# A decoder layer on eight Trainium2 cores: the autocorrelation block rebuilt, its roots and casts put on GpSimd

## The chip, the cores and the metric

The kernel runs on the 8 NeuronCores of one Trainium2 chip. Every core takes 2 of the 16 sequences (128 rows of 512 numbers), and no core talks to another. The metric is the device time of one execution in microseconds (us), that of the slowest core. Engines are named PE (TensorE), DVE (VectorE), ACT (ScalarE), POOL (GpSimd) and SP (SyncE, which here only issues DMAs).

## The reference

Three blocks follow each other, each added to its input and normalised over the row. Cut to what matters:

```python
# 1. autocorrelation, x is [B, C=64, L=512]
f = rfft(x);  corr = irfft(f * conj(f))
weights, delay = top_k(corr, 6)
tmp = softmax(weights)
agg = sum_i x[(l + delay_i) % L] * tmp_i
x = layernorm(x + agg)
# 2. cross attention: hidden = concat(context, x), 16 heads of 96 in 4 groups
q = x @ Wq.T;  k, v = hidden @ Wk.T, hidden @ Wv.T
x = layernorm(x + softmax(q k / sqrt(96)) v @ Wo.T)
# 3. gated FFN; each weight is a quarter tiled 4 times, plus a rank-2 term
lin(x, w, a, b) = x @ tile(w, 4).T + 0.5 * x @ a.T @ b.T
x = layernorm(x + lin(silu(lin(x, w1..)) * lin(x, w3..), w2..))
```

## The kernel before

It is written engine by engine: each engine has its own program, in the order of the text, and semaphores join them. Nothing is scheduled by a planner, so an instruction that waits holds up all that is written behind it on its engine. SP issues nearly all loads, in the order of its text; they share the DMA engines.

**Autocorrelation.** `xT` (x turned, 4 blocks of 128) is folded on DVE into sums and differences. `spectrum` multiplies them with cosine and sine tables `DT` on PE (even and odd frequencies apart), ACT squares (`SQ`), two pairs of matmuls with `CT` give the correlation at lags 0 to 128, DVE mirrors it, finds the six largest (`max`, `match_replace`), and ACT takes the exponentials. The masked weights `WM` are folded to `WF`, turned by PE, sent through `spectrum` again and multiplied with the kept spectrum of x (`XS`) on DVE into `PR` (`prods_done`). The inverse (line 286) gives rows, which DVE adds, scaled by `rsum`, to `ROWSB`, loaded as `xN`. Ahead of that, ACT sums the row (line 528) and DVE takes twice its mean off (line 739, ahead of the products in DVE's text). Then come `bn_stats`, the variance, a root on ACT (line 483) with one Newton step on DVE (`rstd`), and in parallel PE turns the rows into `X1T`.

**Attention.** `project_t` multiplies `X1T` with `WQ`: its first two thirds ahead of the scale, which arrives as a diagonal `DG` times ones (line 364). Keys of the own rows follow. `context_values` (line 233) and `own_values` (lines 240 to 242) make the values; four groups of heads follow (score, softmax, turn, attend, project out). Products with `Wo`, `Wv` and the FFN weights are made of rounded halves: a high part (`WOH`, `W13H`, `WVH`, `BS`), which is a cast to fp32r, and a low part (`WOL`, `W13L`, `WVL`), which POOL makes by subtraction. `BS` is the low-rank table `b13` on 96 partitions.

**FFN.** PE runs `gate_up(0)`, the rank-2 product, `gate_up(1)`, half of `gate_up(2)`, and then waits for `bs_lo` and `ts_lo` before `low_rank(0)` (line 431). `TS` is scaled on DVE behind the root of the second norm. ACT's silu, DVE's product, POOL's `PA`, the turns and the down projection follow, and the last norm.

## Time and profile before

| | |
|---|---|
| time, median of 3 runs | 85.33 us (82.45 to 88.43) |
| profiled execution, slowest core | span 83.9 us (its own time is not listed apart; the median is 1.4 us over this span) |
| spans of the eight cores | 78.4 to 83.9 us |
| PE / weight loads / DVE / ACT / POOL busy | 83% / 71% / 59% / 58% / 45% |
| DMA | 14.75 MB, mean 176 GB/s, nearly all of it in the first 53 us |

Busy shares are means over stages with different limits: PE has one long gap near 20 us, and POOL's work lies almost whole between 24 and 63 us. Starts are counted from the span's start. The rows below are the longest waits, the chain and the instructions of single stages.

### The profile page before, as it was taken

To read this page: it belongs to the slowest core of one execution; us is meant where nothing else is said; L and a number is where in the kernel's file an instruction comes from. 1 tells how busy PE (TensorE), PEld (TensorE's weight loads), DVE (VectorE), ACT (ScalarE), POOL (GpSimd) and SP (SyncE) were. 2 spreads that over 40 slices of the span, in tenths; PEclk is the share of its full clock that TensorE was granted. 3 is DMA by queue.
4 is the path that set the end of the run, shared out by engine and by line. 5 is a ranking of instruction groups with operands and counts; after the bars stand their busy time and mean duration, and the time that the engine had idled before them with its cause. 6 is when DMAs were issued, how large, how long until landed. Compare 5 with 4: busy or idle time off the path is not lost.

```text
span 83.9 us, 1333 instructions; the slowest of 8 cores (78.4 to 83.9 us)
## 1 busy us (share of the span) xinstructions
...
## 2 busy tenths in 40 slices
...
GB/s 11 230 231 226 289 335 302 305 103 202 416 387 286 278 337 275 328 359 317 341 284 317 228 266 244 2 0 0 0 8 0 0 0 0 0 0 0 0 0 125
DMA packets 4029, 14.75 MB, mean 176 GB/s; under 512 B 428, under 2 KB 1580, under 8 KB 3756
## 3 DMA queue, kind: packets, MB, share of 16 engines
...
## 4 chain that ended last, share of the span: by engine, by line
PE 34%; DVE 25%; DMA 19%; ACT 8%; issue 5%; SPq 4%; DVEq 0%
DMA ROWSB<-in_xN 19%; PE bank L226 10%; PE bank L427 5%; PE bank L286 4%; SPq L172 4%; DVE OTL L829 4%; PE bank L308 3%; DVE PT L804 2%; DVE OTH L820 2%; DVE OTL L827 2%; ACT bank L570 2%; PE bank L249 2%; ACT WOH L552 2%; DVE PX L797 2%; PE bank L331 2%
## 5 line engine op out<-in xcount | busy, mean ns | idle before, releaser
L652 POOL TENSOR_TENSOR WOL<-WO,WOH 128x1536 fp32r<-128x1536 f32 x4 | 13.8, 3452 | 2.7 <-ACT WOH L552 2.4
L637 POOL TENSOR_TENSOR WKVR<-WKV,WVH 128x768 fp32r<-128x768 f32 x1 | 1.8, 1812 | 20.7 <-DVE PR L749 20.7
L487 ACT ACT_TABLE_LOAD x6 | 7.7, 1283 | 1.8 <-issue 1.8
L226 PE MATMUL bank<-XT,WQ 128*128 128x128 f32 x72 | 8.5, 275 | 0.0
L226 PEld LDWEIGHTS bank<-XT,WQ 128*128 128x128 f32 x72 | 8.3, 192 | 0.0
L664 POOL TENSOR_TENSOR PA<-Hb,A 128x344 f32<-128x344 f32 x3 | 3.6, 1226 | 8.5 <-DVE Hb L892 8.5
L286 PE MATMUL bank<-IT,PR 128*128 128x128 f32 (+1 forms) x12 | 3.8, 503 | 3.4 <-DVE PR L749 3.4
L656 POOL TENSOR_TENSOR W13L<-W,WKVR 128x688 fp32r<-128x688 f32 (+1 forms) x2 | 6.3, 3148 | 0.1
L331 PE MATMUL bank<-WOH,OTH 128*128 128x256 f32 x24 | 6.3, 298 | 0.0
L286 PEld LDWEIGHTS bank<-IT,PR 128*128 128x128 f32 x12 | 3.1, 331 | 4.4 <-issue 4.0
L647 POOL TENSOR_TENSOR BS<-B,BS 32x2752 fp32r<-32x2752 f32 x1 | 6.1, 6053 | 0.1
L552 ACT ACTIVATE WOH<-WO 128x1536 fp32r<-128x1536 f32 x4 | 5.9, 1485 | 0.1
L249 PE MATMUL bank<-BUSY 128*128 128x512 bf16 x14 | 4.8, 504 | 1.2 <-DVE BUSY L708 1.2
L331 PE MATMUL bank<-WOL,OTH 128*128 128x256 f32 x24 | 5.8, 279 | 0.0
L570 ACT ACTIVATE bank<-bank,nb 128x128 f32<-128x128 f32 x16 | 5.4, 337 | 0.6 <-DVE nb L789 0.5
L210 PE MATMUL bank<-FOLD,DT 128*128 128x128 f32 x16 | 3.5, 369 | 2.5 <-DMA DT<-in_fwd 2.0
L210 PEld LDWEIGHTS bank<-FOLD,DT 128*128 128x128 f32 x16 | 2.8, 258 | 3.7 <-issue 1.5
L331 PE MATMUL bank<-WOH,OTL 128*128 128x256 f32 x24 | 5.4, 286 | 0.1
L789 DVE TENSOR_REDUCE nb<-bank 128x4 f32<-128x512 f32 x4 | 2.8, 692 | 3.3 <-PE bank L308 3.3
L494 ACT ACTIVATE SQ<-bank 128x256 f32<-128x256 f32 x2 | 0.8, 384 | 6.7 <-PE bank L210 6.7
L331 PEld LDWEIGHTS bank<-WOH,OTH 128*128 128x128 f32 x24 | 4.2, 188 | 0.3 <-issue 0.2
L308 PE MATMUL bank<-KC,QC 96*128 96x128 f32 x32 | 4.4, 279 | 0.1
...
## 6 DMA issues: line engine op xcount, KB each, us to landing
...
```

The lines of the kernel that those rows point to most:

```text
L210: ins = pe.matmul(dst[:, im * ROWS:(im + 1) * ROWS], DT[:, kk, im * P:(im + 1) * P], src[:, kk, :], start=k == 0, stop=k == 1)
L226: ins = pe.matmul(dst[:, m * P:(m + 1) * P], wts[:, k, m * P:(m + 1) * P], act[:, k, :], start=i == 0, stop=i == KD - 1)
L249: pe.matmul(dst[:], BUSY[:, 0:P], BUSY[:], start=True, stop=True)
L286: ins = pe.matmul(dst[:, 0:c.stop - c.start], PR[:, part, im, :], IT[:, 2 * part + im, c], start=im == 0, stop=im == 1)
L308: ins = pe.matmul(s_b[v % 2][:, u * P:(u + 1) * P], q, KC[0:HD, v, 2 * b:2 * b + 2].rearrange("p a b -> p (a b)"), start=True, stop=True)
L331: return pe.matmul(wo_acc[n][:, 0:HALF], heads[:, v % 2, m, :], wts[:, v, m, n * HALF:(n + 1) * HALF], start=start, stop=stop)
L487: act.activation(junk[:, n, :], epsb[:], func)
L552: act.activation(WOH[:, v], WO[:, v], ACT.Copy).then_inc(wo_hi, 1)
L570: ins = act.activation(s_b[v % 2][:, u * P:(u + 1) * P], s_b[v % 2][:, u * P:(u + 1) * P], ACT.Exp, bias=nb[:, v % 2, u:u + 1], accum_out= ...
L647: pool.tensor_tensor(BS[LG:2 * LG], B13[LG:2 * LG], BS[LG:2 * LG].bitcast(F32), ALU.subtract).then_inc(bs_lo, 1)
L652: pool.tensor_tensor(WOL[:, v], WO[:, v], WOH[:, v].bitcast(F32), ALU.subtract).then_inc(wo_lo, 1)
L656: pool.tensor_tensor(W13L[:, q], W13[:, q], W13H[:, q].bitcast(F32), ALU.subtract).then_inc(w13_lo, 1)
```

## The change

The even frequencies keep two matmul passes per block; the odd ones use frequencies 4g+1, so that real and imaginary part share tables (`odd_spectrum`). x is no longer loaded as rows: the sum of the six exponentials is added to lag 0 of the weights, so that the spectrum's product already holds x times that sum plus the aggregate. The row mean is dropped by setting frequency 0 to nothing. The scale of the whole no longer matters, since the norm follows; the variance comes from the squared products (`powers`) through four matmuls of one column (Parseval). The inverse has table and product exchanged, so it gives `X1T` directly; the rows are made later by four transposes of `X1N`. All three roots become one POOL instruction (`pow` with -0.5). The casts of `wv` and `b13` move from ACT to POOL, `context_values` moves behind the keys of the own rows, and `b13` is loaded and worked on later. `keep_spectrum` (not in the excerpt) makes the kept spectrum of x in 3 copies a part, in place of `XS` made in 2. Four tables shrink or join (`fwd`, `inv` from 512 to 448 KB, `ctab` with `eye` and a few constants), and `xN` (256 KB) goes.

```diff
             load("wk", WK, wkT)
             load("wv", WV, wvT)
-            load("inv", IT[:], inv)
-            load("xN", ROWSB[:], xN)
-            sp.wait_ge(b13_cleared, 1)
-            for j in range(3):
-                load("b13", B13[LG * j:LG * j + 2 * R], b13)
+            load("inv_even", IT[:, 0:4], inv_even)
+            load("inv_odd", IT[:, 4:7], inv_odd)
...
             for v in range(KV):
                 load(f"wo{v}", WO[:, v], woT[v])
+            sp.wait_ge(b13_cleared, 1)
+            for j in range(3):
+                load("b13", B13[LG * j:LG * j + 2 * R], b13)
             load("a13", A13[:], a13)
...
-            pe.wait_ge(loaded["wv"], 16)
-            context_values(range(0, 2))
-            pe.wait_ge(loaded["eye"], 16)
             for part in range(2):
...
                 turn_pair(part, WF, wt_ps, (2 * part, 2 * part + 1))
-            for part, read in ((0, wt_act), (1, wt_dve)):
-                pe.wait_ge(read, 1)
-                spectrum(wspec[part], WT, wspec_ps, part)
-            context_values(range(2, 3))
-            pe.wait_ge(loaded["inv"], 16)
-            pe.wait_ge(kc_out, 2)
...
+            pe.wait_ge(wt_act, 1)
+            even_spectrum(wspec[0], WT, wspec_ps)
+            pe.wait_ge(wt_dve, 1)
+            odd_spectrum(wspec[1], WT, wspec_ps)
...
+            pe.wait_ge(prods_done, 1)
+            for half in range(2):
                 for im in range(2):
...
+                    ins = pe.matmul(even_b[:, half * ROWS:(half + 1) * ROWS], IT[:, 2 * half + im], PR[:, 0, im, :], start=im == 0, stop=im == 1)
+            ins.then_inc(inv_ps, 1)
...
+            pe.wait_ge(prods_done, 2)
+            pe.matmul(odd_b[:, 0:2 * ROWS], IT[:, 4], PR[:, 1].rearrange("p k r -> p (k r)"), start=True, stop=False)
+            pe.matmul(odd_b[:, ROWS:2 * ROWS], IT[:, 5], PR[:, 1, 0, :], start=False, stop=False)
+            pe.matmul(odd_b[:, 0:ROWS], IT[:, 6], PR[:, 1, 1, :], start=False, stop=True).then_inc(inv_ps, 1)
...
+            for i, col in enumerate((0, 1, 2, 2)):
+                pe.wait_ge(powers, 1 + i // 2)
+                ins = pe.matmul(var_b[:, 0:1], SQ[:, i, :], POWER[:, col:col + 1], start=i == 0, stop=i == 3)
+            ins.then_inc(var_ps, 1)
...
             project_t(q_b[0], WQ[:, 0], X1T, q_ps, range(2, CH))
+            pe.wait_ge(kc_out, 2)
             project_t(kproj, WK, X1N, kx_ps, range(CH), x1n_out)
+            pe.wait_ge(loaded["wv"], 16)
+            context_values(range(KD))
+            for k in range(KD):
+                ins = pe.transpose(x1r_b[:, k * P:(k + 1) * P], X1N[:, k, :], EYE)
+            ins.then_inc(x1r_ps, 1)
+            score(0)
+            queries(1)
             pe.wait_ge(vc_out, 1)
             pe.wait_ge(wv_hi, 1)
-            pe.wait_ge(wv_lo, 2)
+            pe.wait_ge(wv_lo, 1)
             pe.wait_ge(x1_hi, 1)
             pe.wait_ge(x1_lo, 1)
-            own_values(range(0, 2))
-            score(0)
-            queries(1)
-            own_values(range(2, KD))
+            own_values(range(KD))
...
+            act.wait_ge(wt_ps, 1)
+            act.activation(WT[:, 0:2, :], turned[0][:, 0:HALF].rearrange("p (k r) -> p k r", k=2), ACT.Copy).then_inc(wt_act, 1)
             act.wait_ge(kc_ps, 1)
             heads_out(lambda p, m: KCC[p, m], kproj, kc_out)
-            act.wait_ge(wt_ps, 1)
-            act.activation(WT[:, 0:2, :], turned[0][:, 0:HALF].rearrange("p (k r) -> p k r", k=2), ACT.Copy).then_inc(wt_act, 1)
-            act.wait_ge(loaded["xN"], 16)
-            act.activation(XN2[:], ROWSB[:], ACT.Copy, scale=-2.0 / D, accum_out=nm2[:]).then_inc(mean_ready, 1)
...
-            act.wait_ge(loaded["wv"], 16)
-            act.activation(WVH, WV, ACT.Copy).then_inc(wv_hi, 1)
-            act.wait_ge(loaded["b13"], 3 * 16)
-            act.activation(BS[0:3 * LG], B13[0:3 * LG], ACT.Copy).then_inc(bs_hi, 1)
-            for part in range(2):
-                act.wait_ge(x1_ps, part + 1)
-                act.activation(X1T[:, part::2, :], turned[part][:, 0:HALF].rearrange("p (k r) -> p k r", k=2), ACT.Copy).then_inc(x1t_out, 1)
-            root(0)
-            act.wait_ge(vc_ps, 2)
-            for b in range(BC):
-                ins = act.activation(VB[S * (1 - b):S * (2 - b), b, :], vproj[S * b:S * (b + 1), 0:KV * HD], ACT.Copy)
-            ins.then_inc(vc_out, 1)
-            load_table(2, ACT.Exp)
+            act.wait_ge(prods_done, 1)
+            act.activation(SQ[:, 0:2, :], PR[:, 0], ACT.Square).then_inc(powers, 1)
+            act.wait_ge(inv_ps, 1)
+            act.activation(GS[:], even_b[:, 0:HALF].rearrange("p (k r) -> p k r", k=2), ACT.Copy).then_inc(even_out, 1)
+            act.wait_ge(prods_done, 2)
+            act.activation(SQ[:, 2:4, :], PR[:, 1], ACT.Square).then_inc(powers, 1)
+            act.wait_ge(var_ps, 1)
+            act.activation(vh[:, 0, :], var_b[:, 0:1], ACT.Copy).then_inc(var_out, 1)
...
+            act.wait_ge(vc_ps, 1)
+            for b in range(BC):
...
+            def root(n):
+                pool.tensor_tensor(RSTD[:, n, :], vh[:, n, :], MINUS_HALF, ALU.pow).then_inc(rooted, 1)
+            pool.wait_ge(loaded["wv"], 16)
+            pool.tensor_copy(WVH, WV).then_inc(wv_hi, 1)
             pool.wait_ge(wv_hi, 1)
-            pool.wait_ge(prods_done, 2)
-            pool.wait_ge(vc_ps, 1)
-            pool.tensor_tensor(WVL[:, 0:2], WV[:, 0:2], WVH[:, 0:2].bitcast(F32), ALU.subtract).then_inc(wv_lo, 1)
...
+            pool.wait_ge(loaded["consts"], 16)
+            pool.wait_ge(var_out, 1)
+            root(0)
+            pool.tensor_tensor(WVL[:], WV, WVH.bitcast(F32), ALU.subtract).then_inc(wv_lo, 1)
             pool.wait_ge(x1_hi, 1)
...
             pool.tensor_tensor(X1L[:], X1N[:], X1H[:].bitcast(F32), ALU.subtract).then_inc(x1_lo, 1)
-            pool.wait_ge(x1_lo, 1)
-            pool.wait_ge(bs_hi, 1)
...
             for v in range(KV):
                 pool.wait_ge(wo_hi, v + 1)
-                pool.wait_ge(wo_lo if v else bs_lo, max(v, 1))
                 pool.tensor_tensor(WOL[:, v], WO[:, v], WOH[:, v].bitcast(F32), ALU.subtract).then_inc(wo_lo, 1)
...
                 pool.tensor_tensor(W13L[:, q], W13[:, q], W13H[:, q].bitcast(F32), ALU.subtract).then_inc(w13_lo, 1)
+            pool.wait_ge(loaded["b13"], 3 * 16)
+            pool.tensor_copy(BS[0:3 * LG], B13[0:3 * LG]).then_inc(bs_hi, 1)
+            pool.wait_ge(bs_hi, 1)
+            pool.tensor_tensor(BS[LG:2 * LG], B13[LG:2 * LG], BS[LG:2 * LG].bitcast(F32), ALU.subtract).then_inc(bs_lo, 1)
+            pool.wait_ge(bs_lo, 1)
+            pool.wait_ge(measured, 1)
+            root(1)
             pool.wait_ge(loaded["a2"], 16)
-            pool.wait_ge(w13_lo, 2)
...
+            pool.wait_ge(measured, 2)
+            root(2)
...
-                dve.bn_aggr(mv[:, n, :], st6[:, n].rearrange("p a b -> p (a b)")).then_inc(measured, 1)
-                dve.wait_ge(measured, n + 1)
-                mark(dve.tensor_scalar(vh[:], mv[:, n, 1:2], EPS, -0.5, ALU.add, ALU.mult))
...
-                dve.wait_ge(rooted, n + 1)
-                link(dve.reciprocal(y0[:], sd[:, n, :]))
-                link(dve.scalar_tensor_tensor(out=y1[:], in0=y0[:], scalar=y0[:], in1=vh[:], op0=ALU.mult, op1=ALU.mult))
-                dve.scalar_tensor_tensor(out=RSTD[:, n, :], in0=y1[:], scalar=1.5, in1=y0[:], op0=ALU.add, op1=ALU.mult).then_inc(rstd_done, 1)
-                dve.wait_ge(rstd_done, (1, 2, 4)[n])
...
+                link(dve.bn_aggr(mv[:, n - 1, :], st6[:, n - 1].rearrange("p a b -> p (a b)")))
...
             link(dve.scalar_tensor_tensor(out=WM[:], in0=REP[:, 0:D], scalar=LOW, in1=E1[:], op0=ALU.is_le, op1=ALU.mult))
+            dve.wait_ge(sum6, 1)
+            link(dve.tensor_tensor(WM[:, 0:1], WM[:, 0:1], ssum[:], ALU.add))
             dve.tensor_tensor(WF[:, 0:HALF], WM[:, 0:HALF], WM[:, HALF:D], ALU.add).then_inc(wf_done, 1)
-            dve.tensor_tensor(WF[:, HALF:D], WM[:, 0:HALF], WM[:, HALF:D], ALU.subtract).then_inc(wf_done, 1)
-            dve.wait_ge(sum6, 1)
-            link(dve.reciprocal(rsum[:], ssum[:]))
-            link(dve.tensor_scalar(nrs[:], rsum[:], -1.0, None, ALU.mult))
...
-            dve.wait_ge(loaded["xN"], 16)
...
-            link(dve.tensor_scalar(ROWSB[:], ROWSB[:], nm2[:], None, ALU.add))
...
+                dve.wait_ge(xs_copied, 3 * (part + 1))
...
-                ws = wspec[part][:, 0:HALF].rearrange("p (b r) -> p b r", b=2)
-                mark(dve.tensor_tensor(PP[:, part, 0:2, :], ws, XS[:, part, 0:2, :], ALU.mult))
-                mark(dve.tensor_tensor(PP[:, part, 2:4, :], ws, XS[:, part, 1:3, :], ALU.mult))
-                settle()
-                mark(dve.tensor_tensor(PR[:, part, 0, :], PP[:, part, 0, :], PP[:, part, 1, :], ALU.add))
-                dve.tensor_tensor(PR[:, part, 1, :], PP[:, part, 2, :], PP[:, part, 3, :], ALU.subtract).then_inc(prods_done, 1)
...
-            link(dve.scalar_tensor_tensor(out=both, in0=inv_b[0][:, 0:HALF].unsqueeze(1).to_broadcast([P, 2, HALF]),
-                                          scalar=rsum[:], in1=both, op0=ALU.mult, op1=ALU.add))
...
-                measure(0, half)
-            aggregate(0)
-            rstd(0)
-            dve.wait_ge(loaded["eye"], 16)
-            dve.tensor_scalar(DG[:], EYE[:], RSTD[:, 0, :], None, ALU.mult).then_inc(diag_done, 1)
+                ws = wspec[part][:, 0:HALF].unsqueeze(1).to_broadcast([P, 2, HALF])
+                link(dve.tensor_tensor(PP[:, part].rearrange("p (a b) r -> p a (b r)", a=2), ws,
+                                       XS[:, part].rearrange("p (a b) r -> p a (b r)", a=2), ALU.mult))
+                pp = PP[:, part].rearrange("p (a b) r -> p a b r", a=2)
+                dve.tensor_tensor(PR[:, part], pp[:, :, 0], pp[:, :, 1], ALU.add).then_inc(prods_done, 1)
...
+            odd = odd_b[:, 0:HALF].rearrange("p (k r) -> p k r", k=2)
+            dve.tensor_tensor(X1T[:, 0::3], GS[:], odd, ALU.add).then_inc(x1t_out, 1)
+            dve.tensor_tensor(X1T[:, 2:0:-1], GS[:], odd, ALU.subtract).then_inc(x1t_out, 1)
+            dve.wait_ge(rooted, 1)
+            dve.wait_ge(loaded["consts"], 16)
+            dve.tensor_scalar(DG[:], EYE, RSTD[:, 0, :], None, ALU.mult).then_inc(diag_done, 1)
...
-            norm_rows(0)
...
```

Where instructions stand now is shown at two places. POOL, from the start to its last piece of work before the FFN's products, before (BS is the low-rank table, WKVR here holds the low part of `wv` and the high part of `w13`, ISA is a row with no operation of the kernel's text):

```order
L637 ISA
L637 TENSOR_TENSOR WKVR<-WKV,WVH 128x768 [waits prods_done,vc_ps,wv_hi,ones_set]
L640 TENSOR_TENSOR WKVR<-WKV,WVH 128x768 [waits vc_ps,wv_lo]
L643 TENSOR_TENSOR X1L<-XT,X1H 128x512 [waits wv_lo,x1_hi]
L647 TENSOR_TENSOR BS<-B,BS 32x2752 [waits bs_hi,x1_lo]
L652 TENSOR_TENSOR WOL<-WO,WOH 128x1536 [waits bs_lo,wo_hi]
L652 TENSOR_TENSOR WOL<-WO,WOH 128x1536 [waits wo_lo,wo_hi] x3
L656 TENSOR_TENSOR W13L<-W,WKVR 128x688 [waits wo_lo,w13_hi]
L656 TENSOR_TENSOR W13L<-W,WKVR 128x2064 [waits wo_lo,w13_hi]
```

and after the change, from the cast of `wv` on:

```order
L658 CAST WVH<-WKV 128x1536 [waits in_wv]
L655 ISA
L655 TENSOR_TENSOR RSTD<-vh,CONSTS 128x1 [waits var_out,in_consts,wv_hi]
L663 TENSOR_TENSOR WVL<-WKV,WVH 128x1536
L665 TENSOR_TENSOR X1L<-XT,X1H 128x512 [waits x1_hi]
L669 TENSOR_TENSOR WOL<-WO,WOH 128x1536 [waits wo_hi] x4
L672 TENSOR_TENSOR W13L<-W,WKVR 128x688 [waits w13_hi]
L672 TENSOR_TENSOR W13L<-W,WKVR 128x2064 [waits w13_hi]
L675 CAST BS<-B 96x2752 [waits in_b13]
L677 TENSOR_TENSOR BS<-B,BS 32x2752 [waits bs_hi]
L655 TENSOR_TENSOR RSTD<-vh,CONSTS 128x1 [waits measured,bs_lo]
```

The cast and the subtraction of `BS` stood ahead of all `WOL` (the cast on ACT) and now stand behind all `W13L`, and the second root stands behind them; `ISA` stood ahead of an idle engine's first subtraction and now stands behind a cast.

PE around the inverse and the first queries, before (WKV,CTX are the context's values):

```order
L286 MATMUL bank<-IT,PR 128x256 [waits prods_done,kc_out,in_inv]
L286 MATMUL bank<-IT,PR 128x256
L286 MATMUL bank<-IT,PR 128x128 [waits prods_done]
L286 MATMUL bank<-IT,PR 128x128
L286 MATMUL bank<-IT,PR 128x128 [waits prods_done]
L286 MATMUL bank<-IT,PR 128x128
L233 MATMUL bank<-WKV,CTX 128x384
L217 MATMUL bank<-EYE,ROWSB 128x128 [waits mixed]
L217 MATMUL bank<-EYE,ROWSB 128x128
L217 MATMUL bank<-EYE,ROWSB 128x128 [waits mixed]
L217 MATMUL bank<-EYE,ROWSB 128x128
L226 MATMUL bank<-X1T,WQ 128x128 [waits x1t_out,in_wq0]
```

and after, from the keys of the own rows on:

```order
L243 MATMUL bank<-XT,WKV 128x128 [waits x1n_out,kc_out]
L243 MATMUL bank<-XT,WKV 128x128
L243 MATMUL bank<-XT,WKV 128x128 [waits x1n_out]
L243 MATMUL bank<-XT,WKV 128x128 x9
L250 MATMUL bank<-WKV,CTX 128x384 [waits in_wv]
L250 MATMUL bank<-WKV,CTX 128x384 x3
L391 MATMUL bank<-CONSTS,XT 128x128 x4
L328 MATMUL bank<-KC,QC 128x128 [waits q_out,kx_out]
L328 MATMUL bank<-KC,QC 128x128 x3
L243 MATMUL bank<-XT,WQ 128x128 [waits in_wq1]
L243 MATMUL bank<-XT,WQ 128x128 x11
L257 MATMUL bank<-WVH,X1H 128x384 [waits x1_hi,wv_lo,x1_lo,wv_hi,vc_out]
```

The four context value products left the places where PE waited for the front and stand now, with four transposes, between the keys and the scores.

## Rows read from the trace of the kernel before

**Rows 1.** Cores: span and mean granted clock of three of the eight.

```profile
core 3: 78.9 us, clock 0.993
core 5: 83.9 us, clock 0.934
core 7: 78.4 us, clock 0.978
```

**Rows 2.** Chain that ended last, core 5, in order: start us, us, what.

```profile
4.50 15.71 DMA ROWSB<-in_xN
...
20.23 0.73 ACT XN L528 x2
...
23.01 3.75 PE bank L286 x12
...
29.03 2.02 PE bank L226 x16
```

**Rows 3.** The same chain on core 3, one row.

```profile
23.75 2.02 PE bank L226 x16
```

**Rows 4.** Timeline of PE, core 5: start, us, instruction, idle before and its end.

```profile
11.97 2.92 PE L226 MATMUL bank<-CTX,WKV 128*128 128x128 f32 x24 [0.17 <-DMA WKV<-in_wkT]
14.72 1.46 PE L233 MATMUL bank<-WKV,CTX 128*128 128x384 f32 x4
16.01 0.60 PE L217 MATMUL bank<-EYE,WF 128*128 128x128 f32 x4
...
18.75 0.81 PE L233 MATMUL bank<-WKV,CTX 128*128 128x384 f32 x2
...
69.75 0.79 PE L431 MATMUL bank<-BS,TS 96*128 96x344 f32 x4
```

**Rows 5.** Windows of core 5: busy by engine, granted clock, DMA share, GB/s.

```profile
22.00:24.00 2.00, 0.99 (x3) 0.85 (x4) 1.93 (x8) 1.99 (x4) 0.00 (x0) 0.50 1.00 412
...
28.00:30.00 2.00, 1.74 (x14) 1.49 (x12) 0.99 (x5) 1.46 (x5) 1.81 (x1) 0.87 0.98 307
...
30.00:55.00 25.00, 24.49 (x199) 23.10 (x198) 15.62 (x40) 21.02 (x61) 19.34 (x6) 1.00 0.84 268
```

**Rows 6.** Timeline of POOL, core 5.

```profile
0.89 2.39 POOL L628 MEMSET B<- 96x2752 f32 x1
...
24.29 1.81 POOL L637 TENSOR_TENSOR WKVR<-WKV,WVH 128x768 fp32r<-128x768 f32 x1 [20.75 <-DVE PR L749]
...
34.23 6.05 POOL L647 TENSOR_TENSOR BS<-B,BS 32x2752 fp32r<-32x2752 f32 x1
...
53.29 3.50 POOL L652 TENSOR_TENSOR WOL<-WO,WOH 128x1536 fp32r<-128x1536 f32 x1 [1.94 <-ACT WOH L552]
56.93 6.25 POOL L656 TENSOR_TENSOR W13L<-W,WKVR 128x688 fp32r<-128x688 f32 x2
```

**Rows 7.** Timeline of ACT, core 5.

```profile
29.09 0.29 ACT L483 ACTIVATE sd<-mv,epsb 128x1 f32<-128x1 f32 x1
...
51.73 1.48 ACT L552 ACTIVATE WOH<-WO 128x1536 fp32r<-128x1536 f32 x1
```

**Rows 8.** Timeline of DVE, core 5.

```profile
15.24 0.42 DVE L729 TENSOR_TENSOR WF<-WM 128x256 f32<-128x256 f32 x1
...
21.58 0.42 DVE L745 TENSOR_TENSOR PP<-bank,XS 128x256 f32<-128x256 f32 x1
...
22.58 0.28 DVE L749 TENSOR_TENSOR PR<-PP 128x128 f32<-128x128 f32 x1
...
68.60 0.15 DVE L875 TENSOR_SCALAR r<-RSTD 128x1 f32<-128x1 f32 x1
...
68.98 0.29 DVE L879 SCALAR_TENSOR_TENSOR TS<-bank,TS 32x128 fp32r<-32x128 f32 x1
...
79.74 0.21 DVE L688 BATCH_NORM_AGGREGATE mv<-st 128x2 f32<-128x12 f32 x1
...
80.96 0.73 DVE L705 TENSOR_SCALAR ROWSB<-ROWSB,mv,RSTD 128x256 f32<-128x256 f32 x2
```

More of the change, by code:

```diff
@@ L58, in dft_tables, with decoder_layer @@
     ci[0] = (-1.0) ** n
-    co = np.cos(2 * np.pi * np.outer(2 * g + 1, n) / D) * 2.0
-    co[:, LAGS - 1] = 0.0
-    corr = np.stack([ce, ci, co], 1) / D
-    return fwd.astype(np.float32), inv.astype(np.float32), corr.astype(np.float32)
-def decoder_layer(nc, xT, xN, ctxT, wkT, wvT, wqT, woT, w13, w2T, a13, b13, a2, b2, fwd, inv, ctab, eye, out):
+    cq = np.cos(2 * np.pi * np.outer(4 * g + 1, n) / D) * 2.0
+    cq[:, LAGS - 1] = 0.0
+    power = np.full((P, 3), 2.0 / D / D)
+    power[0, 0] = EPS / 4
+    power[0, 1] = 1.0 / D / D
+    consts = np.concatenate([ce / D, ci / D, cq / D, np.eye(P), power, np.full((P, 2), -0.5)], 1)
+    return tuple(a.astype(np.float32) for a in (fwd_even, fwd_odd, inv_even, inv_odd, consts))
+def decoder_layer(nc, xT, ctxT, wkT, wvT, wqT, woT, w13, w2T, a13, b13, a2, b2, fwd_even, fwd_odd, inv_even, inv_odd, consts, out):
     ctx = ExitStack()
@@ L252, in _ @@
             keep_busy(turned[0], 7)
-            for part in range(2):
-                pe.wait_ge(folded, part + 1)
-                spectrum(xspec[part], FOLD, spec_ps, part, ("fwd00", "fwd01") if part == 0 else ("fwd1", "fwd1"))
-            pe.wait_ge(loaded["ctab"], 16)
+            pe.wait_ge(folded, 1)
+            pe.wait_ge(loaded["fwd_even"], 16)
+            even_spectrum(xspec[0], FOLD, spec_ps)
+            pe.wait_ge(folded, 2)
+            pe.wait_ge(loaded["fwd_odd"], 16)
+            odd_spectrum(xspec[1], FOLD, spec_ps)
+            pe.wait_ge(loaded["consts"], 16)
             pe.wait_ge(squared, 1)
@@ L386, in _ @@
             score(3)
+            pe.wait_ge(x1r_out, 1)
             project_out(0, 0)
@@ L477, in _ @@
         def _(act):
-            act.dma_start(DT[:, 0:2, 0:P], fwd[:, 0:2, 0:P]).then_inc(loaded["fwd00"], 16)
-            act.dma_start(CT[:], ctab).then_inc(loaded["ctab"], 16)
-            def root(n):
-                act.wait_ge(measured, n + 1)
-                act.activation(sd[:, n, :], mv[:, n, 1:2], ACT.Sqrt, bias=epsb[:]).then_inc(rooted, 1)
             def load_table(n, func):
@@ L599, in _ @@
             act.activation(X2T[:], x2_b[:].rearrange("p (k r) -> p k r", k=KD), ACT.Copy).then_inc(x2t_out, 1)
-            root(1)
-            load_table(4, ACT.Silu)
             def sum_low(q):
@@ L618, in _ @@
             sum_low(2)
-            load_table(5, ACT.Sqrt)
-            root(2)
-            act.wait_ge(normed, 3)
+            act.wait_ge(normed, 2)
             act.dma_start(out[:, HALF:D], ROWSB[:, HALF:D]).then_inc(stored, 16)
```

207 lines of the change are left out of this document (101 added, 106 removed).

## The prediction, made before the changed kernel ran

> **What bounds the kernel now.** Read the spans of the cores first: they lie from 78.4 to 83.9 us, and the slowest, core 5, sets the time [rows 1]. Then its chain of waits: the early part is a load. `xN` is issued at 4.50 and takes 15.71 us to land, ACT's row sum starts at 20.23, the inverse at 23.01, and the first queries at 29.03 [rows 2]. On core 3 the same queries start at 23.75 [rows 3]: the outlier is this load, and what it does to PE. PE stood idle from about 19.6 to 23.0 and its granted clock fell to 0.50, the lower level of 1.2 GHz, until about 28.5 [rows 4, 5]. From 30 to 55 us PE is busy 24.49 of 25.00 us [rows 5], so work put there lengthens the run. Last, look at POOL, which has 2 us of slack here and there but a fixed chain at the end: the last `WOL` starts right behind ACT's last `WOH`, the two `W13L` take 6.25 us and end at 63.2, and then it is idle while PE reaches `low_rank(0)` at 69.75 [rows 4, 6, 7]. The sum below is made against this core's span of 83.9 us; the median of the runs lies 1.4 us higher, and I add that.
>
> **The front: minus 7.5 us on core 5.** About the same bytes stand ahead of `wk`, so the context's keys still start near 11.97 and end near 14.9 [rows 4]. The folded weights wait for one small extra add of some 0.15 us, against an odd spectrum that starts up to 1 us earlier since its table is smaller and ahead in the queue; I put the first half of `WF` at 15.2 (15.66 before) [rows 8]. With the context values gone the turn starts at 15.4, not 16.01; turns and spectra then take 2.74 us as now (16.01 to 18.75), the passes being of equal total width [rows 4]. Products go from four DVE operations to two: 1.28 us a part now (21.58 to 22.86) [rows 8], about 1.2 then, so the second part is ready at about 19.6. `xN`, its sum, the mean, five row updates, the statistics and the turn back are gone; in their place come the odd inverse (8 passes of 128 columns at 0.122, from 24 in 2.92 [rows 4]: 1.0 us) and one DVE add of 0.42 [rows 8]. PE starts the first queries at 21.5, where core 5 had 29.03 and core 3 had 23.75. The gaps of PE are all under 1 us by then, so its clock stays at the higher level. The variance goes beside this: four small matmuls, an ACT copy of one column like the 0.29 of the present root [rows 7], the power, `DG`. It is needed when two thirds of the queries are done, 2.0 us later [rows 2], and is ready about 1.1 us before that. No POOL power is in the trace: I bound it by 0.1 us and 1.81 (a two-input operation on 768 elements [rows 6]) and take 0.3, nearest to one-column work. At 1.81 the first root would cost 0.4.
>
> **The middle: plus 2.9 us.** Eight passes of context values (four take 1.29 us, 14.72 to 16.01 [rows 4]) are 2.6 us, and the four transposes 0.5. They leave gaps of the front and enter the stretch in which PE is full: 3.1 us, of which I let 0.2 vanish in PE's 0.5 us of idleness there [rows 5]. ACT's casts, table loads and copies that go were beside waits. Together, PE is ready for `low_rank(0)` at 69.75 - 7.5 + 2.9 = 65.15, and ACT's last `WOH`, which ends at 53.2 now [rows 7], ends at 48.6.
>
> **The end of POOL's queue: plus 6.5 us.** The last `WOL` takes 3.50, the `W13L` 6.25 [rows 6]: 48.6 + 3.5 + 6.3 = 58.4. Behind them stand now the cast of `BS`, its subtraction and the second root. The subtraction is 6.05 us [rows 6]. The cast has no row on POOL. From below it is bounded by the memset of the same 96x2752 tile, 2.39 us (0.87 ns an element), which reads nothing; above stands the two-input subtraction of as many elements, 6.05 us (2.20 ns) [rows 6]. I take 6.05, since that row also reads, and writes fp32r; nothing in the trace excludes more. So `bs_lo` comes at 70.5, the root at 70.8. DVE has `r4`, `TS` and its low part behind the root, 0.67 us (68.60 to 69.27) [rows 8] and some hand-overs, so `low_rank(0)` starts at 71.7: PE waits 6.5 us. All that stands behind it on PE waits too: the rest of gate and up, then silu, products, turns.
>
> The Trainium skill (GPSIMD Engine Reference, "Engine selection") says that one-input elementwise work on GpSimd runs roughly at line rate and only two-input work at half of VectorE's. The trace has a row of the second kind alone, 2.20 ns an element, and none of the first. By that rule the cast would be near the lower bound, and the sum 83.1 or 85.9, as in the second and third rival.
>
> **The clock: plus 2.8 us.** After 3.4 us of idleness PE ran at 0.50 from about 22 to 28.5, 5.5 us of it with work [rows 5] (the two windows between those shown read 0.50 too). A 6.5 us wait does the same at 65 us, and the 2.85 us of work up to the last silu, which is on the chain, takes about twice that.
>
> **The tail: minus 0.45 us.** From the aggregate's end at 79.95 to the last scaling at 80.96 are 1.0 us [rows 8]; one small DVE add, the power at 0.3 and two hand-overs are 0.55.
>
> **At nothing:** `b13` lands behind `wo3` but is wanted only at 58 us, with `w13`, which stands behind it in the queue, wanted before. The inverse tables stand where `inv` did, in fewer bytes, and are wanted from 18.5; uncovered, a late one costs its lateness. ACT's first `WOH` may wait a microsecond for `wo0`; the moved context values cover that.
>
> Sum: 83.9 - 7.5 + 2.9 + 6.5 + 2.8 - 0.45 = 88.15, plus 1.4: **89.6 us**.
>
> **Rivals.**
> First, the cast is slower than the two-input row, or other work of the queue is: each microsecond goes straight into the wait. At half as much again (9.1 us) the time is 92.6; range 91 to 96.
> Second, faster than before: the cast costs the memset's 2.39 us. PE then waits 2.9 us. If its clock stays high the span is 83.9 - 7.5 + 2.9 + 2.9 - 0.45 = 81.75, the time 83.1. It decides below a cast of about 2.9 us, with no fall of the clock. Against it: a memset reads nothing, and a fall after 3.4 us of idleness is on record.
> Third, the same cast with the clock falling: 83.1 + 2.8 = 85.9, range 84 to 87.
> Fourth, the first root comes late on top of the main case. `ISA` stands ahead of POOL's first two-input operation. Before, POOL was idle for 20.75 us ahead of that [rows 6], so it cost nothing whatever it took. Now it stands behind the cast of `wv` (`wv` is there by 14.7 [rows 4], 1536 elements at 2.20 ns end at 18.1), and the power behind it is wanted at 22. So it is free up to 4 to 5 us and from there adds one for one, with PE stopped after two thirds of the first queries and all of attention behind that. Its length lies between nothing and 20.75 us; if it loads something, 256 KB take 15.71 us in this crowd of loads [rows 2] and less takes less, so I take half of that, 7 to 8 us, and a delay of 3 us: 92.6, range 91 to 96. The same page of the Trainium skill ("Instruction dispatch") puts the first call of freshly loaded code at about 6 us, unseen in a profile; by that figure the delay would be 1 to 2 us.
>
> **How the numbers follow.** Main case 0.40 (88 to 91), first rival 0.18, second 0.07, third 0.17, fourth 0.18. About 2% is what a measurement of this kernel can tell from no change, that is 83.6 to 87.0 around the median: faster 0.07, same 0.17 and a little of the main case's lower edge, 0.19 together, slower 0.74. If the measured runs of before lie at their lower end, 82.45, the sign only gets firmer. The range leaves out the fastest case and the top of the first and fourth: 84 to 95.
>
> **What would show it.** First queries at 21 to 22 on all cores; context values of 2.6 us between keys and scores; the spread of the cores small; on POOL a cast of `BS` of 2.4, 6 or more us at about 58, and `low_rank(0)` at 70 or later, with the granted clock at 0.50 behind it. A first root later than 23 shows the fourth rival. I would be wrong if POOL's cast is cheap or its queue reaches it earlier than ACT's last `WOH` lets me think, or if the front is held by something else, such as a late table.

## The result, and the profile after

The changed kernel takes **96.61 us** (median of five runs, 96.08 to 99.97), the kernel before on the same chip 84.99 us (82.45 to 88.43). The ratio is 1.165, with a 95% interval of 1.141 to 1.189: slower by a sixth. The forecast was 89.6 us, range 84 to 95. The sign was right, the size and, as the trace shows, the main reason were not. In some executions a die shows a lower clock and takes longer, as cores 0 and 1 (0.83) do in this profile; so the rows of after are from core 7, and ratios with an interval leave such runs out, while medians take in all runs. The spans of before stand in [rows 1].

The spans of the changed kernel by core:

```profile
core 1: 94.8 us, clock 0.828
...
core 5: 90.1 us, clock 0.928
...
core 7: 92.9 us, clock 0.939
```

Every core is slower, not one: core 5, the outlier of before, by 6.2 us, the other seven by 11.5 to 15.1. Read POOL first, because the forecast did:

```profile
13.84 1.46 POOL L658 CAST WVH<-WKV 128x1536 fp32r<-128x1536 f32 x1 [2.58 <-DMA WKV<-in_wvT]
22.68 0.56 POOL L655 TENSOR_TENSOR RSTD<-vh,CONSTS 128x1 f32<-128x1 f32 x1 [7.38 <-ACT vh L557]
23.21 3.42 POOL L663 TENSOR_TENSOR WVL<-WKV,WVH 128x1536 fp32r<-128x1536 f32 x1
...
53.58 3.50 POOL L669 TENSOR_TENSOR WOL<-WO,WOH 128x1536 fp32r<-128x1536 f32 x1 [1.91 <-ACT WOH L566]
57.03 6.25 POOL L672 TENSOR_TENSOR W13L<-W,WKVR 128x688 fp32r<-128x688 f32 x2
63.23 2.47 POOL L675 CAST BS<-B 96x2752 fp32r<-96x2752 f32 x1
65.78 5.97 POOL L677 TENSOR_TENSOR BS<-B,BS 32x2752 fp32r<-32x2752 f32 x1
74.71 0.55 POOL L655 TENSOR_TENSOR RSTD<-vh,CONSTS 128x1 f32<-128x1 f32 x1 [2.96 <-DVE vh L713]
```

The cast of `BS` is cheap (2.47 us) and `bs_lo` is there at 71.75. Now VectorE, by its longest small instructions:

```profile
13.92 1.40 DVE L742 TENSOR_TENSOR WM<-WM,ssum 128x1 f32<-128x1 f32 x1
...
23.28 3.44 DVE L768 TENSOR_SCALAR DG<-CONSTS,RSTD 128x128 f32<-128x128 f32 x1 [0.90 <-POOL RSTD L655]
...
64.44 1.41 DVE L860 TENSOR_TENSOR XQ<-ROWSB 128x128 f32<-128x128 f32 x1
65.77 0.41 DVE L855 SCALAR_TENSOR_TENSOR ROWSB<-bank,ROWSB 128x256 f32<-128x256 f32 x1
...
66.36 5.54 DVE L860 TENSOR_TENSOR XQ<-ROWSB 128x128 f32<-128x128 f32 x1
71.94 0.35 DVE L864 SCALAR_TENSOR_TENSOR XC<-XQ,m 128x128 f32<-128x128 f32 x1
```

Before the change the same instructions, in the same shapes, took (core 5):

```profile
30.25 0.29 DVE L767 TENSOR_SCALAR DG<-EYE,RSTD 128x128 f32<-128x128 f32 x1
...
64.16 0.29 DVE L861 TENSOR_TENSOR XQ<-ROWSB 128x128 f32<-128x128 f32 x1
...
64.98 0.28 DVE L861 TENSOR_TENSOR XQ<-ROWSB 128x128 f32<-128x128 f32 x1
```

Lay the two lists side by side: `DG` ends at 26.72, `WVL` at 26.63; the first `XQ` ends at 65.85, the cast at 65.70; the second at 71.90, the subtraction at 71.75; the add to one column of `WM` at 15.32, the cast of `WVH` at 15.30. Each of the four stands still (it has started and does not end) until GpSimd is done. What reads a bank in between (L855, 65.77) takes its usual 0.41. PE waits behind two of them:

```profile
22.19 2.02 PE L243 MATMUL bank<-X1T,WQ 128*128 128x128 f32 x16
26.86 0.76 PE L384 MATMUL bank<-DG,ONES 128*128 128x128 f32 x2 [2.65 <-DVE DG L768]
...
32.35 2.75 PE L250 MATMUL bank<-WKV,CTX 128*128 128x384 f32 x8
34.94 0.60 PE L391 MATMUL bank<-CONSTS,XT 128*128 128x128 f32 x4
35.38 1.05 PE L328 MATMUL bank<-KC,QC 96*128 96x128 f32 x8
...
72.35 0.48 PE L440 MATMUL bank<-CONSTS,XC 128*128 128x128 f32 x1 [6.18 <-DVE XC L864]
...
78.85 0.80 PE L457 MATMUL bank<-BS,TS 96*128 96x344 f32 x4
```

`low_rank(0)`, the last of these rows (69.75 in [rows 4]), starts 7 us after `bs_lo`, and PE has no gap in front of it: the wait that the forecast was built on does not exist. The gap is ahead of `XC`, and the windows show its second price, the granted clock behind it (columns: window, its length, busy time of PE, PEld, DVE, ACT and POOL, granted clock, DMA share, GB/s):

```profile
28.00:30.00 2.00, 2.00 (x12) 2.00 (x11) 1.23 (x5) 0.63 (x1) 0.79 (x1) 0.50 0.99 356
...
70.00:72.00 2.00, 0.00 (x0) 0.00 (x0) 1.97 (x2) 0.00 (x0) 1.75 (x1) 0.81 0.00 0
...
74.00:76.00 2.00, 2.00 (x9) 1.99 (x9) 0.65 (x4) 0.82 (x2) 0.55 (x1) 0.50 0.00 0
```

At 0.50, the level of 1.2 GHz, PE does the first part of gate and up until 78. Not every core pays this price twice: behind the gap at `DG` the clock fell on cores 3, 5 and 7, and stayed at 1.00 on cores 2, 4 and 6, whose context's keys had run at the lower one.

### The profile page after: what moved, and what is told of

Read it like the earlier page. It is cut to its first block, busy times and chain, and to the rows that moved or that the text cites. A ratio compares the mean times of both kernels' runs of the same rounds, so it can differ in the third digit from the quotient of the medians.

```text
span 94.8 us, 1309 instructions; the slowest of 8 cores (90.1 to 94.8 us)
## 1 busy us (share of the span) xinstructions
PE 76.6 (81%) x463; PEld 67.7 (71%) x463; DVE 54.2 (57%) x123; ACT 38.6 (41%) x105; POOL 42.2 (45%) x26
## 4 chain that ended last, share of the span: by engine, by line
PE 61%; DVE 13%; DMA 9%; issue 8%; SPq 2%; ACT 2%; POOL 2%; POOLq 1%; DVEq 0%
PE bank L243 19%; PE bank L351 9%; DMA WKV<-in_wkT 9%; DVE XQ L860 6%; PE bank L453 6%; PE bank L328 5%; PE bank L346 4%; DVE DG L768 4%; PE bank L250 3%; PE bank L337 2%; SPq L188 2%; PE bank L467 2%; PE bank L457 2%; PE bank L222 1%; PE bank L301 1%
## 5 line engine op out<-in xcount | busy, mean ns | idle before, releaser
L243 PE MATMUL bank<-XT,WQ 128*128 128x128 f32 x72 | 10.1, 308 | 0.0
L243 PEld LDWEIGHTS bank<-XT,WQ 128*128 128x128 f32 x72 | 9.9, 223 | 0.0
L655 POOL TENSOR_TENSOR RSTD<-vh,CONSTS 128x1 f32<-128x1 f32 x3 | 1.7, 552 | 15.9 <-DVE vh L713 8.9
L243 PE MATMUL bank<-CTX,WKV 128*128 128x128 f32 x24 | 4.4, 362 | 2.8 <-DMA WKV<-in_wkT 2.8
L243 PEld LDWEIGHTS bank<-CTX,WKV 128*128 128x128 f32 x24 | 4.2, 275 | 3.0 <-issue 3.0
L860 DVE TENSOR_TENSOR XQ<-ROWSB 128x128 f32<-128x128 f32 x2 | 6.0, 2996 | 0.0
L686 POOL TENSOR_TENSOR PA<-Hb,A 128x344 f32<-128x344 f32 x3 | 2.7, 922 | 6.3 <-DVE Hb L890 5.8
L351 PEld LDWEIGHTS bank<-WOL,OTH 128*128 128x128 f32 x24 | 4.9, 220 | 0.1
L346 PE MATMUL bank<-PT,VB 128*96 128x256 f32 x16 | 4.9, 436 | 0.0
L328 PEld LDWEIGHTS bank<-KC,QC 96*128 96x128 f32 x32 | 4.6, 222 | 0.4 <-issue 0.4
```

The costliest lines, as they stand in the source:

```text
L243: ins = pe.matmul(dst[:, m * P:(m + 1) * P], wts[:, k, m * P:(m + 1) * P], act[:, k, :], start=i == 0, stop=i == KD - 1)
L328: ins = pe.matmul(s_b[v % 2][:, u * P:(u + 1) * P], q, KC[0:HD, v, 2 * b:2 * b + 2].rearrange("p a b -> p (a b)"), start=True, stop=True)
L346: ins = pe.matmul(pv_b[v][0:HD, b * 2 * P:(b + 1) * 2 * P], VB[:, b, v * HD:(v + 1) * HD], PT[:, v % 2, 2 * b:2 * b + 2, :].rearrange("p a ...
L351: return pe.matmul(wo_acc[n][:, 0:HALF], heads[:, v % 2, m, :], wts[:, v, m, n * HALF:(n + 1) * HALF], start=start, stop=stop)
L860: mark(dve.tensor_tensor(XQ[:, n, :], ROWSB[:, 2 * n * P:(2 * n + 1) * P], ROWSB[:, (2 * n + 1) * P:(2 * n + 2) * P], ALU.add))
```

## The experiments

Ratios compare with the kernel before, measured beside each run on the same chip; different runs can come from different chips.

**Theory A**: VectorE and GpSimd share a way into SBUF, and an instruction of VectorE that needs it stands until GpSimd's ends. **Theory B**: the end of GpSimd's queue, with `bs_lo` and the second root, sets the time, as forecast. **Theory C**: the context values and turns that were moved fill PE.

**Let DG go first.**

```
+ pool.wait_ge(diag_done, 1)
  pool.tensor_tensor(WVL[:], WV, WVH.bitcast(F32), ALU.subtract).then_inc(wv_lo, 1)
```

> The changed kernel, but GpSimd subtracts WVL only after the diagonal DG is made. Theory A (a VectorE instruction that reads SBUF with both its ports stands still while GpSimd works): DG takes 0.29 us, not 3.44, TensorE's first gap shrinks from 2.65 us to under 0.5, the clock does not fall there, and the kernel gains 3 to 4.5 us: 92 to 93.6. Theory B (the end of GpSimd's queue sets the time, by its ready time for BS and the second root): WVL is later by 0.3 us, nothing else: 96.6. Theory C (the moved context values and row turns fill TensorE): 96.6.

92.12 us (90.0 to 92.26), against 83.69 of before beside it. `DG` takes 0.29 us, and PE's gap of 2.65 us is gone. The cast and the `XQ` are as they were (1.40 and 5.55 us). Against the changed kernel's 96.61 that is 4.5 us from one added wait; B and C expected none. These two medians come from different sets of runs, but the rows give the same. PE again, core 7:

```profile
23.67 2.02 PE L243 MATMUL bank<-X1T,WQ 128*128 128x128 f32 x16
...
32.36 1.06 PE L328 MATMUL bank<-KC,QC 96*128 96x128 f32 x8
```

From the first queries to the first scores are 8.69 us here, and within 0.02 of that on all cores; in the changed kernel they are 13.19 on cores 3, 5 and 7, where the clock fell, and 11.57 or 11.58 on cores 2, 4 and 6, where it did not. So the held `DG` costs 4.5 us with the lower clock and 2.9 without.

**BS in GpSimd's gap.** The two instructions leave their place behind `W13L`, and the `b13` load stands ahead of `wq`.

```
  pool.tensor_tensor(X1L[:], ...)
+ pool.wait_ge(x1_lo, 1)
+ pool.wait_ge(loaded["b13"], 3 * 16)
+ pool.tensor_copy(BS[0:3 * LG], B13[0:3 * LG]).then_inc(bs_hi, 1)
+ pool.wait_ge(bs_hi, 1)
+ pool.tensor_tensor(BS[LG:2 * LG], ..., ALU.subtract).then_inc(bs_lo, 1)
```

> The changed kernel with b13 loaded ahead of wq and BS cast and subtracted on GpSimd right behind X1L, where VectorE's two-input work reads PSUM. Theory A: both XQ take 0.29 us (1.41 and 5.54 in the changed kernel), XC comes 6.3 us earlier, the clock stays high, another 2.4 us: about 88, range 86.5 to 89.5. The gap at DG stays 2.65 us. Theory B expects a gain as well, but only what low_rank(0) waited for bs_lo, which had been there for 7 us: 0. Theory C: 96.6.

89.08 us (87.45 to 90.27), 1.055 of before (1.040 to 1.070). Both `XQ` take 0.29 and 0.28 us. On core 3 `XC` comes at 64.83 and `low_rank(0)` at 69.29, 4.46 behind it, where core 7 of the changed kernel had 6.91. Moving the load is part of this edit; the next two runs free or block `XQ` without it.

**The same fault put into the kernel before.** One instruction is moved; the waits on `bs_lo` and `w13_lo` around it follow (not shown).

```
- pool.tensor_tensor(BS[LG:2 * LG], B13[LG:2 * LG], BS[LG:2 * LG].bitcast(F32), ALU.subtract).then_inc(bs_lo, 1)
  for v in range(KV):
...
      pool.tensor_tensor(W13L[:, q], W13[:, q], W13H[:, q].bitcast(F32), ALU.subtract).then_inc(w13_lo, 1)
+ pool.tensor_tensor(BS[LG:2 * LG], B13[LG:2 * LG], BS[LG:2 * LG].bitcast(F32), ALU.subtract).then_inc(bs_lo, 1)
```

> The kernel before, with one instruction moved: GpSimd's subtraction of BS stands behind the two W13L, not ahead of the first WOL. It then runs from about 63 to 69 us on the slowest core (58 to 64 on core 3), ready 0.5 us before low_rank(0) asks for it. Theory B and the plain reading of a queue: no change, 85.0. Theory A: the first XQ waits for its end, 4 to 5 us, and TensorE's clock falls behind the gap, 2 us more: 90 to 92.

89.94 us, 1.080 of before (1.069 to 1.090), just under theory A's 90 to 92. GpSimd, then VectorE, then PE on core 3:

```profile
59.13 6.00 POOL L658 TENSOR_TENSOR BS<-B,BS 32x2752 fp32r<-32x2752 f32 x1
```

```profile
60.03 5.25 DVE L862 TENSOR_TENSOR XQ<-ROWSB 128x128 f32<-128x128 f32 x1
...
65.79 0.28 DVE L862 TENSOR_TENSOR XQ<-ROWSB 128x128 f32<-128x128 f32 x1
```

```profile
66.52 0.47 PE L414 MATMUL bank<-EYE,XC 128*128 128x128 f32 x1 [4.76 <-DVE XC L866]
```

Nothing of the change is in this kernel, and nothing asks for the moved result before `low_rank(0)`. So neither B nor C is needed to make a kernel this much slower, and A is enough.

**The wait that was forecast.**

```
+ pool.wait_ge(row_folded, 1)
  pool.wait_ge(loaded["b13"], 3 * 16)
  pool.tensor_copy(BS[0:3 * LG], B13[0:3 * LG]).then_inc(bs_hi, 1)
```

> The changed kernel, with the cast and subtraction of BS held back until XC is made. bs_lo comes about 2.5 us later than in the changed kernel, near 74.2, and the second root behind it near 74.8. Theory A: XQ takes 0.29 us, XC is at 65.6, TensorE works until about 70 and then waits for bs_lo and the root until about 76, 3 us before the 78.85 of the changed kernel: 93 to 95. Theory B (the wait for bs_lo is what costs): 99. This run prices the wait that the prediction forecast.

97.15 us (95.87 to 100.1), 1.156 of before (1.140 to 1.172): about as the changed kernel (1.165), which neither theory gave. The `XQ` are free, and PE waits later, for what the forecast named (core 3):

```profile
77.81 1.49 PE L457 MATMUL bank<-BS,TS 96*128 96x344 f32 x4 [5.83 <-DVE TS L878]
```

My 93 to 95 left out that the lower clock now falls on the work behind `low_rank(0)`: from there to the last scaling are 13.4 us here (77.81 to 91.24) and 11.1 in the changed kernel (78.85 to 89.93). Of the 3 us that I expected to win ahead, this core wins 1.04 over core 7 of the changed kernel, since its context's keys took 5.46 us at the lower clock and not 2.92; the cores with keys of 2.92 win 2.3 to 5.9. Behind it 2.35 are lost on every core. So a wait of this size costs about the same in either place: spans of 89.5 to 94.2 us against 90.1 to 94.8.

**Fill the gap.**

```
- keep_busy(x2_b, 7)
+ keep_busy(x2_b, 32)
```

> The changed kernel with 32 filling matmuls, not 7, while TensorE waits for XC: they last about 7.7 us and end near where XC comes. The gap stays, the clock does not fall. This prices the clock's share of the gap: low_rank(0) comes 5.0 us behind XC, as it did before the change (4.45 with the root on ScalarE), not 6.9: about 2 us less, 94 to 95. If the lower clock cost nothing, 96.6 or slightly more.

93.69 us (92.99 to 94.67), 1.140 of before (1.116 to 1.163), a little under the 94 to 95 that I expected. `XQ` is blocked as ever (5.58 us), but the clock stays (core 3):

```profile
71.62 0.33 PE L440 MATMUL bank<-CONSTS,XC 128*128 128x128 f32 x1 [0.80 <-DVE XC L864]
75.68 0.80 PE L457 MATMUL bank<-BS,TS 96*128 96x344 f32 x4
```

From `XC` (71.22) to `low_rank(0)` are 4.46 us, not 6.91. The clock's share of the second gap is 2.45 us on core 7, 2.5 on cores 2, 3 and 4, and 1.1 and 1.2 on cores 5 and 6; the forecast had 2.8 for its own gap.

**Another engine for DG.**

```
- dve.tensor_scalar(DG[:], EYE, RSTD[:, 0, :], None, ALU.mult).then_inc(diag_done, 1)
+ act.wait_ge(rooted, 1)
+ act.activation(DG[:], EYE, ACT.Copy, scale=RSTD[:, 0, :]).then_inc(diag_done, 1)
```

> The changed kernel with DG made by ScalarE's activation and not by VectorE; GpSimd's WVL stays right behind the root, so DG again runs beside it. Theory A (VectorE and GpSimd share ports, ScalarE has its own): DG takes 0.25 to 0.35 us beside WVL, and the gain is that of the first run, 3 to 4.5 us: 92 to 93.5. If GpSimd's long instruction slows every engine that reads SBUF, DG takes over 3 us there too, and the time stays at 96.6.

91.77 us (91.53 to 92.22), 1.118 of before (1.099 to 1.137). ScalarE works beside the same GpSimd instruction (core 7):

```profile
24.95 3.44 POOL L666 TENSOR_TENSOR WVL<-WKV,WVH 128x1536 fp32r<-128x1536 f32 x1
25.01 0.40 ACT L560 ACTIVATE DG<-CONSTS,RSTD 128x128 f32<-128x128 f32 x1 [0.76 <-POOL RSTD L658]
```

From the first queries to the first scores are 8.69 us here too. So a GpSimd instruction that slows every engine is ruled out.

**Which forms stand.** 39 pairs of one VectorE and one GpSimd instruction, then the reverse. A pair is:

```
dve.memset(ACC[:, 2:3], 1.0).then_inc(go, 1)             # releases GpSimd's instruction
done(dve.tensor_reduce(ACC[:, 3:4], PB[:], AX.X, ALU.max))   # 0.69 us, from a bank
done(V[name](dve))                                       # the form
```

> None of the reference is computed: each of 13 forms of VectorE instruction is issued about 0.7 us into a GpSimd instruction that runs some 2.4 to 3.4 us (a two-input subtraction, a cast, a memset), then four short GpSimd instructions are issued into a VectorE one of 3 us. Theory A: beside the two-input subtraction and the cast, the forms with two SBUF inputs and the one-input forms from SBUF to SBUF of 128 columns (tensor_scalar, copy) stand until GpSimd ends, 1.5 to 2.7 us in place of 0.29; the ones with an input in PSUM, the reduce, the statistics and a tensor_scalar of one column take their usual time. Beside the memset only the one-input SBUF forms stand. If the blocking is a matter of length or of partitions and not of ports, the forms do not differ. The reverse: short GpSimd instructions stand behind a long VectorE one too, those that read SBUF behind the two-input form.

Beside the two-input subtraction (3.42 us), on VectorE: two SBUF inputs, one of them a bank, `tensor_scalar` by a column, the same on one column:

```profile
11.58 3.08 DVE L98 TENSOR_TENSOR VC<-VA,VB 128x128 f32<-128x128 f32 x1
...
15.55 0.29 DVE L99 TENSOR_TENSOR VC<-PB,VB 128x128 f32<-128x128 f32 x1
...
19.43 3.00 DVE L100 TENSOR_SCALAR VC<-VA,COL 128x128 f32<-128x128 f32 x1
...
31.11 0.21 DVE L103 TENSOR_SCALAR VC<-VA,COL 128x1 f32<-128x1 f32 x1
```

`copy`, cast and `tensor_scalar` with a constant or of 127 columns stand like L100, the two-input form with a scalar like L98; the reduce, the statistics, a `tensor_scalar` from a bank (0.29 each) and the memset (0.17) do not. What is held ends 0.15 us or less behind GpSimd's. Beside the cast (2.48 us) it is the same list, about 2.1 us each. Beside a memset of GpSimd (2.39 us) the two kinds part:

```profile
100.59 0.29 DVE L98 TENSOR_TENSOR VC<-VA,VB 128x128 f32<-128x128 f32 x1
...
106.25 1.95 DVE L100 TENSOR_SCALAR VC<-VA,COL 128x128 f32<-128x128 f32 x1
```

And it works both ways. GpSimd's one-column power stands behind 3.02 us of VectorE's two-input add, and a memset does not; behind 1.59 us of VectorE's `tensor_scalar` the memset stands too (1.53):

```profile
144.18 3.20 POOL L170 TENSOR_TENSOR GD<-GA,GB 128x1 f32<-128x1 f32 x1 [0.47 <-DVE ACC L152]
147.82 0.20 POOL L171 MEMSET GD<- 128x128 f32 x1 [0.44 <-DVE ACC L152]
```

The Trainium skill (SBUF — State Buffer, "Who interferes with whom") has this as an exclusive lock on a pair of ports that VectorE and GpSimd share: VectorE takes it with two SBUF inputs, against GpSimd's reads only, or in a two-port mode, and whoever issues second stands for the whole instruction. This case's traces agree in every pair above.

**Mend both.** The first two edits together.

> The changed kernel with both moves: WVL behind DG, and BS cast and subtracted behind X1L with b13 loaded early. Theory A: DG and both XQ take 0.29 us and no gap of TensorE over 1 us is left behind the first queries, so the gains of the two moves add up. The first gave about 4.5 us, the second about 7.5: 84.5 to 86 against 83.7 to 85 of the kernel before. Theory C (the moved context values cost 2.9 us more on TensorE than they did before, whatever GpSimd does) expects the same run to stay at least 2 us above before.

85.16 us (84.28 to 85.45), before 84.98 (83.83 to 85.88). There is no interval for this pair; by the medians the two mends take back what was lost, to 0.2 us. Theory C, which wanted at least 2 us more than before, fails.

**WVH behind WF**, on top.

```
+ pool.wait_ge(wf_done, 2)
  pool.tensor_copy(WVH, WV).then_inc(wv_hi, 1)
```

> The run with both moves, and GpSimd casts WVH only after WF is made. Theory A: the one-column add to WM took 1.40 us on cores where it fell beside that cast and 0.16 where it did not. So cores on which wv lands early gain up to 1.25 us, the others nothing; the time of the slowest core falls by 0 to 1.2 us: 83.5 to 85.5. WVH is wanted only at own_values, 15 us later.

84.79 us (83.99 to 85.59). The one-column add takes 0.16 us on all eight cores. In the changed kernel only core 7 had the 1.40 us; on core 0 the cast held the first half of `WF` instead (1.59 us, not 0.43), on cores 3 and 5 it was the cast that took longer (1.75 and 1.67 us, not 1.46) while VectorE made `WF`, and on the others it came later. The gain of 0.4 us is inside the scatter.

**Context values where they were.**

```
  project_t(kproj, WK, CTX, kc_ps)
+ context_values(range(0, 2))
...
  odd_spectrum(wspec[1], WT, wspec_ps)
+ context_values(range(2, 3))
...
+ context_values(range(3, KD))                # behind the inverse
...
- context_values(range(KD))                   # behind the keys of the turned rows
```

> The kernel of the run with WVH behind WF, with the context values put back where they stood before the change: two chunks behind the context's keys, one behind the spectra, one behind the inverse. The prediction charged 2.6 us for moving them out of gaps. If that holds, this run is 2 to 2.6 us faster than the one with WVH behind WF. If the gaps are not there any more (0.26 us ahead of the spectra, 0.56 ahead of the inverse on core 3, with keys that end later than WF), it gains at most 0.8 us and may lose 0.5.

84.24 us (83.23 to 84.81), 0.55 us less than with `WVH` behind `WF`, which is inside the scatter: the 2 to 2.6 us of the forecast are not there, and the passes find few gaps. The other end of the story is in the keys ahead of them. In the run with `WVH` behind `WF`, core 7, PE was idle for 2.80 us when `wk` landed, and the keys took 4.54 us at the lower clock, in the kernel before 2.92 [rows 4]:

```profile
12.44 4.54 PE L243 MATMUL bank<-CTX,WKV 128*128 128x128 f32 x24 [2.80 <-DMA WKV<-in_wkT]
```

```profile
12.00:14.00 2.00, 1.56 (x10) 1.59 (x11) 1.88 (x5) 1.33 (x6) 0.00 (x0) 0.78 0.97 338
14.00:16.00 2.00, 2.00 (x11) 2.00 (x11) 0.24 (x1) 0.00 (x0) 1.46 (x1) 0.50 1.17 258
```

**Fill that gap too**, in both orders, and in the kernel before (there into the bank of `vproj`).

```
+ keep_busy(turned[0], 6)
  pe.wait_ge(loaded["ctx"], 16)
  pe.wait_ge(loaded["wk"], 16)
```

> The kernel with context values early, plus six idle-filling matmuls of 512 columns (about 1.4 us) between the autocorrelation and the context's keys, which compute nothing. On the cores where TensorE idles 1.8 to 2.8 us ahead of the keys, the keys take 4.54 us at the lower clock, on the others 2.92. If idleness there is what lowers the clock, all cores take 2.9 to 3.0 and the slowest gain about 1.3 us: 82.5 to 83.5, the first version that beats the kernel before, by 1.5 to 2.5%. If the clock falls for another reason, it stays at 84.2.

> The same filling, with the context values in the changed kernel's place, behind the keys of the turned rows. Against the run without the filling (84.79) about 1.3 us less: 83 to 84; against the version with the values early 0.3 to 0.8 us more, as without the filling.

Values early: 0.992 of before (0.982 to 1.002), its quickest run 80.97 us. Values late: 0.986 (0.969 to 1.003), its quickest run 80.70. Neither is settled against before by its interval. Values late came out below the 83 to 84 that I gave, and not behind values early. The keys took 4.36 to 4.85 us on five of the eight cores of the changed kernel. In the last run below they take 2.92 us on all eight.

> The kernel before, with the same six filling matmuls ahead of the context's keys. On its profiled cores TensorE idled 0.17 to 1.24 us there and the keys took 2.92 us on six cores, 3.45 and 3.76 on two. If the lower clock on the keys comes with the gap that the change opened (1.4 to 2.8 us), the filling is worth nothing here, or costs up to 0.8 us: 0 to 1% slower than before. If the filling is simply good, it gains 1.3 us here too.

> The mended kernel with late values and the filling once more, on another chip and beside the kernel before with the filling: by its profile all eight cores end within 0.6 us of 78.6, where those of the kernel before lie between 78.4 and 83.9. 1 to 2.5% faster than before if the first measurement (0.986) holds, within 1% if it was an accident of the load on its chip.

The kernel before with the filling: 83.01 us, 1.000 of before (0.995 to 1.005). The mended kernel: **81.07 us**, **0.979** (0.973 to 0.984), on the same chip as the first time and not, as planned, on another; its spans are even:

```profile
core 0: 78.8 us, clock 0.981
...
core 2: 77.4 us, clock 0.992
...
core 5: 78.2 us, clock 0.994
```

So the filling gains nothing in the kernel before. The rebuilt autocorrelation, with GpSimd's queue put in order and the gap filled, beats the kernel before by 1.6 to 2.7%, and the same kernel before with its gap filled by as much (81.07 against 83.01 us). What the filling alone gives the mended kernel is argued, not measured: no pair of runs on one chip has it with and without. The rows for it are the keys, 4.3 to 5.5 us on seven cores in the run with `WVH` behind `WF` and 2.92 on all with the filling, 1.4 to 2.5 us less.

## Why the prediction was wrong, point by point

- **The end of POOL's queue, plus 6.5 us: the step that failed.** It priced what comes late when GpSimd has more to do there, and not what GpSimd's running does to VectorE. The wait for `bs_lo` is not on the path (71.75 against 78.85). The 6.18 us of PE's gap come from the two `XQ`, 1.41 and 5.54 us in place of 0.29. What the runs showed in its place is VectorE held by GpSimd. That my 6.5 us and the gap of 6.18 are nearly alike is chance: mine was made of a cast at 6.05 us (2.47 measured) and a queue that starts at 48.6 (53.58 measured).
- **The bound of the cast.** I took the upper end of 2.39 to 6.05 us. The row is 0.90 ns an element over 2752. The Trainium skill (GPSIMD Engine Reference, "Engine selection") puts one-input work roughly at line rate, and the trace agrees: 0.90 ns beside the memset's 0.87. I had set this against rows of another kind. With the right value the forecast's mechanism alone would have given the third rival, 85.9, and been further off: the high bound was luck for the number.
- **The front, minus 7.5 us.** The first queries at 22.19, forecast 21.5, are near. But `DG`, charged with nothing because 1.1 us of slack stood behind it, took 3.44 us: 2.65 us of gap and then PE at 0.50. The first experiment prices both at 4.5 us, the second cause of the miss. The 7.5 us were also counted from one outlier core, 29.03 [rows 2]; the other seven started at 23.29 to 25.36, and all eight of after at 20.77 to 23.39, so seven cores gained 1.0 to 3.4 us. And "its clock stays at the higher level" was wrong ahead of the keys: they took 4.36 to 4.85 us on five cores, cores 0 and 1 among them.
- **The middle, plus 2.9 us.** The rows are as forecast (2.75 us of context values, 0.60 of transposes). Moving them back gains only 0.55 us, as the gaps they had come from were mostly gone.
- **The clock, plus 2.8 us.** Right in kind, measured 2.45 on core 7 and 1.1 to 2.55 on the other undisturbed ones, behind another gap.
- **The tail, minus 0.45 us.** The power takes 0.55 us, not 0.3. From the aggregate's end (89.07) to the last scaling (89.93) are 0.86 us, a gain of 0.15.
- **The fourth rival** is false: the first root starts 0.17 us after `vh` ends (22.51).

The sum again with the measured terms, on core 7: the forecast's 81.75 with neither blocking nor fall of the clock but a wait of 2.9, less that wait, is 78.9, near the 78.8 of the slowest core of the mended kernel (core 7 had its keys in 2.92 us, so nothing is added for them). Add 4.5 for `DG`, 6.4 for the `XQ` (1.41 and 5.54, less 0.57), 2.45 for the clock behind them: 92.25. The add to `WM` brings up to 1.25 more, 93.5. The span is 92.9, so 0.6 us too much is counted somewhere. The forecast had counted none of these but the clock.

Two signs were in the trace of before and I passed them over. A sum over `Hb` and `A2` took 1.23 us beside GpSimd's `PA` and the next 0.51 us without it (core 5):

```profile
74.49 1.23 DVE L887 SCALAR_TENSOR_TENSOR CORR<-Hb,A 128x344 f32<-128x344 f32 x1
...
75.65 0.51 DVE L887 SCALAR_TENSOR_TENSOR REP<-Hb,A 128x344 f32<-128x344 f32 x1
```

And an instruction of one column, in the Newton step (line 696), took 0.41 us in place of 0.22 beside the second `WVL`. A row that is twice as long as its neighbour of the same shape asks what the neighbour engine does at that time.
